# One stream of slots instead of ten phases in a two-layer attention kernel, with row maxima carried to the score products by DMA

**Profiler page.** One profiled execution on the slowest core, in us unless ns is written; L12 is line 12 of the kernel. 1 busy time (PEld: TensorE's weight loads), 2 busy tenths in 40 slices (PEclk: granted clock), 3 DMA queues, 4 the chain that ended last, 5 costly groups with the idle time before them and its releaser, 6 DMA issues. The chain is left out here.

```text
span 1519.1 us, 47445 instructions
## 1 busy us (share of the span) xinstructions
PE 1261.5 (83%) x19488; PEld 727.6 (48%) x19488; DVE 805.7 (53%) x1772; ACT 909.3 (60%) x1692; POOL 685.8 (45%) x1405
## 2 busy tenths in 40 slices
PE   2584999999998784999999998899985788888885
PEld 1431555555555431555555554344332555555553
DVE  4254666666666553455555553612276455555553
ACT  0162566666666563677777775744475677777773
POOL 0003666766666303556566641011101666666640
PEclk9997999999999996999999998999998899999995
DMA  2502445454444203444444440000001554454424
GB/s 66 155 22 56 92 80 107 78 100 79 92 92 82 55 1 61 75 90 91 91 85 81 81 75 1 1 0 0 0 1 33 102 91 92 91 91 92 91 47 111
DMA packets 136905, 103.78 MB, mean 68 GB/s; under 512 B 14681, under 2 KB 136434, under 8 KB 136690
## 3 DMA queue, kind: packets, MB, share of 16 engines
q1 hardware_dynamic: 136690, 100.75, 34.1%
HBM read 9.08 MB, written 4.19 MB: 9 GB/s over the span
## 5 line engine op out<-in xcount | busy, mean ns | idle before, releaser
L555 DVE TENSOR_REDUCE negmax<-ps_nat 128x8 f32<-128x616 f32 (+1 forms) x384 | 361.0, 940 | 386.5 <-PE ps_nat L456 224.8
L645 ACT ACTIVATE p<-ps_st 128x1024 f32<-128x1024 f32 (+1 forms) x256 | 261.1, 1020 | 117.5 <-PE ps_st L490 117.3
L507 PE MATMUL ps_po<-p,vz 77*32 77x128 f32 (+1 forms) x6144 | 247.9, 279 | 26.7 <-issue 24.7
L645 ACT ACTIVATE p<-ps_st,key_bias 77x1024 f32<-77x1024 f32 x128 | 141.6, 1106 | 59.8 <-PE ps_st L490 59.6
L483 PE MATMUL ps_st<-stacks 64*77 64x128 bf16 (+1 forms) x3072 | 156.5, 222 | 24.2 <-ACT p L645 21.9
L507 PEld LDWEIGHTS ps_po<-p,vz 77*32 77x32 f32 (+1 forms) x6144 | 145.6, 109 | 64.1 <-issue 29.7
L456 PE MATMUL ps_nat<-stacks 64*128 64x77 bf16 (+1 forms) x3072 | 134.1, 208 | 50.3 <-DMA stacks<-parts 46.6
L688 POOL TENSOR_TENSOR ot<-vv,den 128x256 f32<-128x256 f32 x192 | 139.6, 727 | 73.2 <-ACT den L637 72.0
L700 POOL TENSOR_TENSOR whole<-whole,parts 128x512 f32<-128x512 f32 x96 | 98.4, 1025 | 146.5 <-ACT parts L608 146.5
L674 POOL CAST nm<-negmax 128x32 bf16<-128x32 f32 x192 | 40.2, 209 | 269.4 <-DVE negmax L555 269.4
L490 PE MATMUL ps_st<-mt,pick_bf 64*77 64x128 bf16 (+1 forms) x3072 | 151.5, 218 | 9.1 <-ACT mt L630 9.0
(11 more groups left out here) (142 smaller groups left out, 2099.6 us busy)
## 6 DMA issues: line engine op xcount, KB each, us to landing
stacks<-parts SPq DMA_DIRECT2D x512, 128.0 KB, 3.3
stacks<-parts SPq DMA_DIRECT2D x256, 77.0 KB, 2.6
p<-in_x_dram SPq DMA_DIRECT2D x16, 256.0 KB
out_dram<-p SPq DMA_DIRECT2D x16, 256.0 KB, 2.4
p<-in_ctx_dram SPq DMA_DIRECT2D x16, 154.0 KB
ht<-in_L_xcond_adaLN_W_dram SPq DMA_DIRECT2D x1, 576.0 KB
w<-in_L_xcond_mlp_W_dram SPq DMA_DIRECT2D x2, 256.0 KB
wqkv<-in_L_xcond_qkv_W_dram SPq DMA_DIRECT2D x1, 192.0 KB
```

Source lines behind the costliest of these rows:

```text
L507: m = t.matmul(bank[32 * g:32 * g + 32, S * p:S * p + S], c.vz[0:nk, i % 2, j, g, 32 * hh:32 * hh + 32], c.p[0:nk, hh, S * g:S * g + S], s ...
L555: v.tensor_reduce(c.negmax[:, step % 2, 8 * p:8 * p + 8].rearrange("p (h g) -> p h g", h=2), c.nat_pair[:].rearrange("p (h n) -> p h n", h ...
L645: a.activation(c.p[0:nk, 2 * p:2 * p + 2, :].rearrange("p h n -> p (h n)"), c.st_pair[0:nk, :], ACT.Exp, bias=bias).then_inc(exped, 1)
```

**Timings so far.**

- median of 3 runs: 1523.62 us (1522.91 to 1529.98)
- the profiled execution: time, span: 1520.85 us, 1519.1 us
- granted TensorE clock, mean: 0.951
- busy: PE, PEld, DVE, ACT, POOL: 1261.5, 727.6, 805.7, 909.3, 685.8 us
- stages, from their edges in the trace: setup 0 to 32, load to 83, n1 to 121, sa to about 543, n2 to 579, ca to 938, n3 to 976, MLP to 1093, n4 to 1131, n5 to 1159, xa to 1487, store to 1519

**Task.**

```python
x = x + g_msa * attn(rope(ln1(x) @ qkv_W), mask) @ attn_out_W   # 16 heads of 8, 128 keys
x = x + g_x * attn(lnc(x) @ cq_W, ctx @ ck_W, ctx @ cv_W) @ co_W # 77 keys
x = x + g_mlp * (gelu(ln2(x) @ mlp_W1 + b1) @ mlp_W2 + b2)       # 128 -> 512 -> 128
x = x + (attn(ada_ln(x) @ Wq + bq, ada_ln(ctx) @ Wkv + bkv) @ Wp + bp)  # 77 keys
# ln: (x - mean) / sqrt(var + eps), then a factor and a shift per sequence and feature
```

**Modification.** The phases from n1 to the store become one, `main_phase`, with one loop over slots for each engine. There are 3 x 128 units, and 35 slots for the MLP between the second and the third attention; the loop begins 26 slots ahead of the first unit. A class `Plan` writes out which job stands in which slot, in which of the two projection banks, and which counts of the semaphores belong to it.

- Normalisation is done per group, some ten slots ahead of its projections (`norm`), or with the earlier places of `norm_early` in the MLP's slots: centre and mean square on PE through the projection banks, a copy of the centred values to SBUF (`xc`; by ACT in the self attention, by DVE else), square, Ln and Exp on ACT, and all three products with factor and shift on POOL (`apply_norm`). `ht` holds three groups instead of sixteen. The context's normalisation runs in the MLP's slots.
- The maxima: `turn_max` is three slots ahead of its unit, DVE makes the copy, and SP brings the 48 rows by a DMA (`bring_max`) into rows of the query stacks that no part uses; the same rows of the key stacks hold 1. L490 and its picking matrix are gone. `natural` runs AHEAD = 6 units further on.
- The stacks of self attention have three buffers instead of two, `parts` two; q, k and rotated copies share one `part`.
- The output projection is split in two jobs in two slots (o, o2). In the last attention it is written token by token: a transpose of `xt`, two products and a bias row, so that DVE's add is the final result and SP stores it group by group.
- In the MLP's slots ACT changes between the tables of Gelu and of Ln/Exp (`need_log_exp`).

The core of the diff (what is left out is marked):

```diff
-def norm_phase(nc, c, name, src, dst, n, factor, shift, ctx):
...
+AHEAD = 6
+LEAD = 20
+MLP_SLOT = 2 * NG * PER
+MLP_SLOTS = 35
...
+class Plan:
+    def __init__(self):
+        for i in range(GROUPS):
+            b = slot_of(PER * i) - LEAD
+            for kind, r in ((("q", 0), ("qr", 1), ("k", 2), ("kr", 3)) if i < NG else (("q", -1), ("k", 1))):
+                self.add(self.late, b + r, (kind, i))
+            if 2 * NG <= i < 2 * NG + 4:
+                self.norm_early(("n", i), b - 6)
+            else:
+                self.norm(("n", i), b - (6 if i < NG else 12 if i < NG + 4 else 13))
+            self.add(self.late, b + (14 if i < NG else 18), ("v", i))
+            first, second = (LEAD + 17, LEAD + 19) if i < NG - 2 else (LEAD + 16, LEAD + 17)
+            if i == GROUPS - 1:
+                first = second = LEAD + 12
+            self.add(self.late, b + first, ("o", i))
+            self.add(self.late, b + second, ("o2", i))
+        for g in range(NG):
+            if g < 2:
+                self.norm(("mlp", g), MLP_SLOT + 2 * g - 6)
+            else:
+                self.norm_early(("mlp", g), MLP_SLOT + 2 * g - 3)
+            self.norm_early(("ctx", g), MLP_SLOT + 2 * g + 1)
...
+    def norm(self, which, s):
+        wait = 0 if self.copied_by_act(which) else 1
+        self.add(self.late, s, ("c", which))
+        self.add(self.late, s + 2 + wait, ("m", which))
+        self.add(self.pool_norm, s + 4 + wait, which)
+    def norm_early(self, which, s):
+        self.add(self.early, s, ("c", which))
+        self.add(self.early, s + 1, ("m", which))
+        self.add(self.pool_norm, s + 1, which)
...
+            def out_part(i, parts):
+                if i < 2 * NG:
...
+                else:
+                    for b in [2 * p + x for p in parts for x in range(2)]:
+                        n = G * (i - 2 * NG) + b
+                        t.matmul(bank[:, D * b:D * b + D], c.xt[:, S * n:S * n + S], c.eye[:], start=b == 0, stop=False, skip_group_check=True)
+                        for p in range(2):
+                            m = t.matmul(bank[:, D * b:D * b + D], c.ot[:, i % 2, p, S * b:S * b + S], c.wo[:, 2, p, :],
+                                         start=False, stop=p == 1 and b == G - 1, skip_group_check=True)
...
             def transposed(u):
+                if p == 0:
+                    pe.wait_ge(max_here[step % 2], 16 * (step // 2 + 1))
...
-                if p == 0:
-                    pe.wait_ge(max_kept, step + 1)
-                for g in range(4):
-                    for h in range(2):
-                        m = t.matmul(c.ps_st[h][0:nk, S * g:S * g + S], c.pick_bf[half(h), 4 * (2 * p + h) + g:4 * (2 * p + h) + g + 1].broadcast_to([64, nk]),
-                                     c.mt[half(h), step % 2, :], start=False, stop=g == 3, skip_group_check=True)
...
+            for slot in slots:
+                for job in plan.early.get(slot, []):
+                    run(job, slot)
+                if even(unit_at(slot + 3)):
+                    turn_max(unit_at(slot + 3) // 2)
...
+            def need_log_exp():
+                if table[0] != "natural_log_exp_and_others":
+                    a.preload_act_table_set("natural_log_exp_and_others")
+                    table[0] = "natural_log_exp_and_others"
...
+            def apply_norm(which):
...
+                pool.wait_ge(rooted, k + 1)
...
+                p.tensor_tensor(dst, c.xc[:, k % 3, 0:w], c.nrm[:, k % 3, 0:w], ALU.mult).then_inc(multiplied, 1)
+                pool.wait_ge(multiplied, k + 1)
+                for b in range(G):
+                    at = G * (i % NG) + b
+                    part = dst[:, n * b:n * b + n]
+                    m = p.tensor_scalar(part, part, c.mod[:, factor, at:at + 1], c.mod[:, shift, at:at + 1], ALU.mult, ALU.add)
+                m.then_inc(applied, 1)
...
+            def bring_max(step):
+                i, j = step // G, step % G
+                sp.wait_ge(max_kept, step + 1)
+                sp.dma_start(qst[7 * (1 - i % 2):128:24, i % 3, :, S * j:S * j + S], c.mt[:, step % 2, :]).then_inc(max_here[step % 2], 16)
...
+            for slot in slots:
+                if even(unit_at(slot + 3)):
+                    bring_max(unit_at(slot + 3) // 2)
+                for i, x, t in at_slot.get(slot, []):
+                    bring_stack(i, x, t)
```

More of the change, by code:

```diff
@@ L384, in attention_phase @@
[L384 to L394 removed]
+    even = lambda unit: unit is not None and unit % 2 == 0
@@ new lines, in centre @@
+            def centre(job):
+                which, i = job[1]
+                src, w = norm_of(job[1])
+                if which == "n" and NG <= i < 2 * NG:
+                    pe.wait_ge(taken, plan.taken["o", i - NG])
+                if which == "n" and i >= 2 * NG:
+                    pe.wait_ge(mlp_added, i - 2 * NG + 1)
+                if which == "mlp":
+                    pe.wait_ge(taken, plan.taken["o", NG + i])
+                at = w * (i % NG)
+                t.matmul(bank_of(job)[:, 0:w], c.centre[:], src[:, at:at + w], start=True, stop=True).then_inc(pj_full, 1)
@@ new lines, in _ @@
+            for slot in slots:
+                in_self = slot < NG * PER + PER
+                coming = plan.dve_jobs.get(slot, [])
+                for job in coming if in_self else []:
+                    read(job)
+                g, second = mlp_group(slot - 4)
+                if 0 <= g < NG and not second:
+                    gate_mlp(g)
+                if even(unit_at(slot + 3)):
+                    keep_max(unit_at(slot + 3) // 2)
+                if unit_at(slot + AHEAD) is not None:
+                    maxima(unit_at(slot + AHEAD))
+                if even(unit_at(slot - 3)):
+                    read_out(unit_at(slot - 3) // 2)
+                for job in [] if in_self else coming:
+                    read(job)
@@ L712, in _ @@
[L712 to L720 removed]
+                p.tensor_copy(parts[:, md[1], w], parts[:, md[0], w])
@@ new lines, in _ @@
+            for slot in slots:
+                if even(unit_at(slot + 4)):
+                    split_maxima(unit_at(slot + 4) // 2)
+                if even(unit_at(slot - 5)):
+                    normalise(unit_at(slot - 5) // 2)
+                g, second = mlp_group(slot - 4)
+                if 0 <= g < NG and not second:
+                    add_mlp(g)
+                for which in plan.pool_norm.get(slot, []):
+                    apply_norm(which)
+                for which, i, x in at_slot.get(slot, []):
+                    which(i, x)
```

856 lines of the change are left out of this document (448 added, 408 removed).

**Predicted.** TensorE's queue was taken to set the pace, with holes and seams between stages; setup and load, start, self, cross, MLP, last attention and end summed to 1278, with 1.75 around the span 1280 us, range 1225 to 1355.

**Outcome.** The kernel now needs 12.1% less time.

The changed kernel takes 1343.87 us (median of 4 runs, 1336.55 to 1344.26); the kernel before, on the same chip, took 1526.8 (4 runs, 1522.91 to 1531.19). The ratio is 0.879, with a 95% interval of 0.875 to 0.883. The prediction said 1280 with a range of 1225 to 1355: the sign is right, the gain is 183 us of the 241 forecast, and the time is 64 us over the forecast and inside the range. The profiled execution took 1344.21 us, its span was 1342.4. Of all runs in this document only three of the ten of e1 (1560.64 to 1591.46 us, at granted clocks of 0.854 to 0.878) were in a slower state than the others of their kernel, and no ratio or reading uses them.

The account below looks back on a forecast made before the run.

Parts of the forecast that it names:

- the 0.3 left for waits: Self and last attention: 0.3 us a group added to TensorE's summed work for remaining waits.
- beside TensorE, with 15% to spare: Self: GpSimd, with the norms' scaling moved to it, works 18.9 of 22.2 us a group, hidden beside TensorE.
- rival 3: GpSimd or its lateness sets the slots: groups of 24.5 us in self, 20.8 and 19.7 elsewhere; 1349 us, chance 0.13.
- the forecast's 21.9 to 22.2: Self: TensorE's summed work of 21.9 us a group, 22.2 with 0.3 left for waits.
- the prediction's last sentence: Any stage with no engine over 85% would mean an unseen chain of waits, making the prediction wrong by it.
- the forecast's 46: Start: 46 us from 83.5 to the first exponentials, for norms, GpSimd's splitting, maxima splits and chain; bounds 39 and 60.
- rival 1: Slots close up further: waits in self and last attention vanish, L490 gives 0.32; 44 us less, 1236 us, chance 0.17.
- rival 2: MLP: ScalarE's table switches cost more than their loads, so it sets the pace; 30 to 55 us more, chance 0.13.
- rival 4: Maxima by DMA land late, at 7 us instead of 3.3, making the kernel slower than before; 1550 us, chance 0.03.
- rival 5: The stream doesn't overlap: a wait ties stages together, only L490's time goes, some seams stay; 1430 us, chance 0.04.
- The price of 0.23: Removing the maxima product L490 saves 0.23 us of TensorE in each of 384 units, range 0.22 to 0.32.
- Cross-check: Whole kernel: TensorE's busy time of 1261.5 less L490's 151.5 leaves 1110 us.

Follow-up runs that it names:

- e1: The kernel before without the maxima product L490, exponents scaled by 1e-6 and the wait for the maxima's copy moved ahead of the score product: ratio 1.0036.
- e7: The changed kernel with GpSimd's takes of queries and keys in self placed behind the maxima's split, nothing left out: 1308.76 us, ratio 0.8588 to the kernel before.
- e4: The changed kernel with three of GpSimd's four factor-and-shift instructions left out of each norm: 1311.07 us, ratio 0.8613 to the kernel before.
- e12: e7 with the norms of the first two cross groups three and two slots later: 1306.78 us, ratio 0.8551 to the kernel before.
- e13: e7 with three of GpSimd's four factor-and-shift instructions left out of each norm: 1293.98 us, ratio 0.8469 to the kernel before.
- e2: The changed kernel with eight products of zeros per unit added in the place of L490: 1383.84 us, ratio 0.9083 to the kernel before.
- e9: The changed kernel with Gelu replaced by a square, so ScalarE switches no tables in the MLP: 1330.12 us, ratio 0.8714 to the kernel before.
- e6: The changed kernel with the maxima's turn, copy and DMA two slots ahead of the unit instead of three: 1312.95 us, ratio 0.861 to the kernel before.
- e11: e7 with eight products of zeros per unit added in the place of L490: 1364.98 us, ratio 0.8936 to the kernel before.
- e8: e7 with ScalarE's splits also ahead of its norm and value activations in self: 1306.98 us, ratio 0.8568 to the kernel before.
- e10: e7 with the maxima's turn two slots ahead instead of three: 1308.56 us, ratio 0.8561 to the kernel before.

**Why the prediction was right, and where it wasn't.**

*Gain and sum.* The reading that held is the first: TensorE's queue sets the pace, the seams are what can be won. Cross and MLP together are 496.5 us against 500, the end 12.4 against 11. Cross at 20.0 a group against 19.8 shows that the count of instructions times their distance in the queue was right. In the MLP's stage the whole is right, 187 us against 189; its groups take 8.6 to 14.0 us from Gelu to Gelu, 11.1 in the mean, and the 10.6 of the sum stands without the jobs of the last attention that fall among them. One reading of the kernel before was off: 376, 317 and 291 us were divided by 16, but these stretches hold fewer than 16 groups. From start to start its groups take 24.1, 20.4 and 18.4 us, not 23.5, 19.8 and 18.2, so that self's holes were 2.5 us a group and not 1.9. The forecast was added up from pieces, and changes by it only in the 0.3 left for waits.

*Self.* The step that failed is "beside TensorE, with 15% to spare". The load was sized rightly: GpSimd was to have 18.9 us a group and has 298.46/16 = 18.7, although a norm costs 1.30 + 4 x 0.453 = 3.1 instead of the 2.7 taken. But a queue with 15% to spare can still be late at one place, and four times a group TensorE can't go on without 1 us of short work from it. This is rival 3, at 24.6 for the 24.5 that it gave for self and not at all in cross (20.0 for its 20.8) nor in the last attention. That its 1349 comes so near to the measured time is luck: its 32 us for cross and the last attention didn't come, and the last groups of self, the start and the clock in the last attention made up for them. The prediction named what is queued behind a waiting norm, the splits of q and k, and followed them to the stacks; it left out the split of the maxima, which stands in the same queue and has the shorter way to TensorE. e7 shows that the forecast's 21.9 to 22.2 was TensorE's true price in the groups before the last four; with these, self still takes 375 us in e7, 20 over the forecast. ScalarE at 251.87/16 = 15.7 and VectorE at 16.5 are a little under their 16.4 and 17.5.

*The last four groups of self* (16 us over) were not in the sum. I priced the jobs of cross that are done in self's slots as if they only changed places; e4, e12 and e13 show that GpSimd's work there is a part of it (4.4 us of group 12 in e12, 9 us in all in e13). The windows of the kernel after at about groups 12 and 13 show no engine over 86 and 80%, both at the full clock:

```profile
433.00:461.00 28.00, 24.10 (x446) 12.26 (x430) 16.95 (x33) 17.74 (x32) 21.44 (x40) 1.00 0.48 81
461.00:486.00 25.00, 20.06 (x394) 10.87 (x394) 17.17 (x34) 15.84 (x28) 18.07 (x35) 1.00 0.49 91
```

So it is a chain of waits, as the prediction's last sentence warned; which one holds group 13 stays open.

*Start.* 10.5 us over, inside its bounds of 39 to 60 (it took 57.3 from 83.5; the four terms of the forecast's 46 add up to 45). POOL and PE of the kernel after:

```profile
107.87 1.27 POOL L921 TENSOR_TENSOR ht<-xc,nrm 128x512 f32<-128x512 f32 x1
109.24 1.74 POOL L926 TENSOR_SCALAR ht<-ht,mod 128x128 f32<-128x128 f32 x4
```

```profile
111.13 2.04 PE L477 MATMUL ps_pj<-ht,wqkv 128*128 128x512 f32 x2 [6.95 <-POOL ht L926]
```

TensorE waits 6.95 us for the second group's norm, which stands behind the first group's takes on GpSimd, and 4.72 for the first group's. I had added up each engine's work, but not that a group's norm is queued behind the takes of the one before, so that TensorE and GpSimd wait for each other in turn.

*Last attention.* 292.6 for 282. Eight of sixteen groups are at 17.8, faster than the 18.7 of the sum (so far rival 1 was right for this stage). What is over lies in groups 0, 1, 12 and 13 of it, at 20.8, 22.7, 23.3 and 18.8, with granted clocks of 0.84, 0.62, 0.71 and 0.73. In group 0 a wait of 3.76 us stands ahead of half the clock, and in group 12 one of 1.87 us for a stack's landing; ahead of the low stretches of groups 1 and 13 (from 1061 and 1290) no wait is longer than 0.7 us, so that what lowers the clock there stays open. PE's timeline and the windows of the kernel after:

```profile
1041.11 0.30 PE L545 MATMUL ps_po<-eye_bf,nm 128*48 128x128 bf16 x1 [3.76 <-POOL nm L874]
```

```profile
1038.00:1042.00 4.00, 0.90 (x17) 0.76 (x17) 0.95 (x3) 0.78 (x2) 3.67 (x11) 0.88 0.59 78
1042.00:1046.00 4.00, 4.00 (x54) 2.34 (x50) 1.44 (x2) 3.32 (x5) 2.85 (x7) 0.50 0.03 7
```

In e2, where more products stand in the slots, groups 1, 12 and 13 run at clock 1.00 and take 18.3, 17.9 and 17.5 us, less than here with 8 more products in each of their units.

*MLP, rival 2.* ACT in the kernel after, one change to Gelu:

```profile
920.62 0.46 ACT L795 ACTIVATE nrm<-nrm 128x308 f32<-128x308 f32 x1
921.10 1.28 ACT L833 ACT_TABLE_LOAD   x1
922.39 1.27 ACT L833 ACTIVATE p<-ps_st,vec 128x512 f32<-128x512 f32 x2
```

The load takes 1.28 us, the activation ahead of it ended 0.02 before, the next begins 0.01 after. So this switch costs its load and nothing beside it; the chance that rival 2 had from the earlier trace rows falls, and 8 of the 41 us of loads are on the path (e9). The Trainium skill (ScalarE: Activation LUTs, What ACT_TABLE_LOAD costs) gives 1283 ns, which the trace has, and a drain of 1380 ns with each switch, which this trace doesn't show; its 13 us more in the MLP's stage didn't come.

*Maxima by DMA, rival 4, and rival 5.* The chain was hidden, as argued. e6 shows how much room there was: one slot. Nor did a wait tie the stages together: the seams are gone from the slices.

*L490.* The price of 0.23 is right, 1.8 a group of cross in e2 and e11. Its worth isn't: 88 us were to come from it, 40 came. In the changed kernel the waits for GpSimd hid some, and the clock took up to 40; in cross, which has no holes, it is worth its full price, in the last attention 1.4 a group. These are the same us that are missing in self and in the last attention above, not further ones: set against the forecast with the product put back (29.4 us a stage), e2 is 23 us over in self and 13 under in the last attention, where the changed kernel is 45 and 11 over.

*Cross-check.* TensorE's busy time was to be about 1110 and is 1196.5: the step was wrong. The 151.5 us of L490's group are records of 0.39 us, each overlapping the next piece; what leaves TensorE's busy time with them is nearer the 88 us of the distances. e1, which takes them out of the kernel before, lowers busy time by 27 us only, at a lower clock; e2, which puts as many back, raises it by 52, at a higher one. The clock adds a little: TensorE was busy in 83 us of half-clock time before and in 103 after, which is worth some 10 us.

*Best version.* e12, e8, e10 and e7 (1306.8 to 1308.8 us) compute everything and beat both kernels: 0.855 to 0.859 of the kernel before, and by the ratios 2.3 to 2.7% under the changed one; among themselves they can't be told apart.

**What to carry to other kernels.**

A helper engine that serves several customers from one in-order queue is not described by its busy share: list for each wait of the bound engine what is queued ahead of its releaser, and put short work that the bound engine needs soon ahead of long work that is due later. Here that order took 24 us of TensorE's waits out of twelve groups in which GpSimd is busy for 76% of the time, and the kernel became 31 to 35 us faster. And work taken off TensorE was worth its duration here only where TensorE had no holes (in cross, and nearly so in self with its order mended); elsewhere the time went into other waits and into a lower granted clock. So close the holes first, or together with the removal.

**What the runs showed of the hardware.**

- The granted clock falls in a running loop, not only at phases' edges. In e1, with 3072 products fewer on TensorE (and other exponentials), its mean fell from 0.951 to 0.910, and a group of the same work took 22.6 instead of 18.2 us at a mean of 0.70. Putting products back raised it to 0.989 (e2). The Trainium skill (TensorE: Matmul & The Clock Gate, Part 1) says that the ratio of the clock gate follows how busy TensorE has been; these rows agree. In e1 the lower clock ate what other waits had left of the edit's gain.
- A low stretch can outlast the wait ahead of it: after the wait of 3.76 us at 1041 TensorE was busy for 4.00 of 4.00 us at 0.50.
- A GpSimd instruction of 128 columns with two operands per partition takes 453 ns (414 with 77 columns), more than a third of a product of 512 columns (1295).
- 32 table loads of 1.28 us in one stage cost 8 us: most of them fall beside TensorE's work, and the activations around the load shown above follow it at 0.01 to 0.02 us.
